# Attention outputs split into two f16 parts per head, straight from PSUM

### What does this kernel compute?

```python
q, k, v = (layernorm(h) @ w for w in (w_q, w_k, w_v))     # 128 -> 512 = 8 heads x 64
s = einsum('qhd,khd->qhk', q / sqrt(64), k)
e = exp(s - max(s))
attn = einsum('khf,qhk->qhf', v, e) / e.sum(-1)           # 512 tokens x 512
h = h + attn @ w_out + b_out                              # 512 -> 128
```

### What was edited?

The output buffer `o` in fp32 and the tasks `split` and `split_low` go. `head_output` writes the high f16 part of its head from PSUM, and then, with one instruction for each of the four chunks, the low part: sums times reciprocal minus the high part. `o_parts` becomes double-buffered by the parity of the sequence, and the transposes wait for the last head instead of for a split.

```diff
@@ -1133,7 +1133,7 @@
 
 
 FIRST_MAX = 11
-SPLIT, TURN = (2, 4, 6, 9), (13, 17, 21, 25)
+TURN = (13, 17, 21, 25)
 
 
 def background_tasks():
@@ -1141,8 +1141,6 @@
 
     tasks = [[] for _ in range(STEPS_A)]
     for c in range(CHUNKS):
-        tasks[SPLIT[c]].append(("split", c))
-        tasks[SPLIT[c] + 2].append(("split_low", c))
         tasks[8 + c].append(("v", c))
         tasks[TURN[c]].append(("turn", c))
         tasks[TURN[c] + 1].append(("turned", c))
@@ -1177,8 +1175,7 @@
         nm = m.sbuf("shift", [P, STEPS_A], F16)
         nmT = m.sbuf("shiftT", [STEPS_A, 2, P], F16)
         rec = m.sbuf("reciprocal", [P, 2, CHUNKS])
-        O = m.sbuf("o", [P, 2, CHUNKS, INNER])
-        op = m.sbuf("o_parts", [P, PARTS, CHUNKS, INNER], F16)
+        op = m.sbuf("o_parts", [P, 2, PARTS, CHUNKS, INNER], F16)
         OT = m.sbuf("oT", [P, CHUNKS, PARTS, CHUNKS, P], F16)
         psS = m.psum("psS", [P, 3, SEQ])
         psV = m.psum("psV", [P, 2, SEQ])
@@ -1190,14 +1187,14 @@
         placed = [[m.sem(f"placed{p}{g}") for g in range(GROUPS_A)] for p in range(2)]
         shift_in = [m.sem(f"shift_in{p}") for p in range(2)]
         (ones_ready, qk_full, qk_hi, qk_lo, v_full, v_hi, v_ready, max_full, max_done, shift_ready,
-         shift_turned, shiftT_ready, s_full, p_full, p_ready, p_lo, av_done, rec_ready, o_ready, o_hi, o_lo, turn_full, turn_done,
+         shift_turned, shiftT_ready, s_full, p_full, p_ready, p_lo, av_done, rec_ready, o_ready, o_hi, turn_full, turn_done,
          out_full, out_done) = (m.sem(n) for n in (
              "ones_ready", "qk_full", "qk_hi", "qk_lo", "v_full", "v_hi", "v_ready", "max_full", "max_done",
              "shift_ready", "shift_turned", "shiftT_ready", "s_full", "p_full", "p_ready", "p_lo", "av_done", "rec_ready", "o_ready", "o_hi",
-             "o_lo", "turn_full", "turn_done", "out_full", "out_done"))
+             "turn_full", "turn_done", "out_full", "out_done"))
         block = ctx.enter_context(nc.Block())
         TASKS = background_tasks()
-        AHEAD, BEHIND = ("qk", "v", "max", "shift"), ("split", "split_low", "turn", "turned", "out")
+        AHEAD, BEHIND = ("qk", "v", "max", "shift"), ("turn", "turned", "out")
 
         def schedule(engine, task, step, tasks_first=False, lag=0):
 
@@ -1231,7 +1228,7 @@
             sequence(SEQS - 1, 1, False, True)
             step(SEQS, 0, 0)
 
-            for kinds, tiles in (("split", "split_low"), range(CHUNKS)), (("turn", "turned"), (0, 1)), (("out",), (0,)), (
+            for kinds, tiles in (("turn", "turned"), (0, 1)), (("out",), (0,)), (
                     ("turn", "turned"), (2,)), (("out",), (1,)), (("turn", "turned"), (3,)), (("out",), (2, 3)):
                 for j in tiles:
                     for kind in kinds:
@@ -1318,7 +1315,7 @@
                         pe.wait_ge(turn_done, (b - 1) * CHUNKS)
                     T.transpose(turned16[0:STEPS_A, 0:P], nm[:, :], ident16[:, :]).then_inc(shift_turned, 1)
                 if kind == "turn":
-                    pe.wait_ge(o_lo, b * CHUNKS + j + 1)
+                    pe.wait_ge(o_ready, (b + 1) * HEADS)
                     if j > 0:
                         pe.wait_ge(turn_done, b * CHUNKS + j)
                     elif not (isinstance(b, int) and b >= SEQS - 2):
@@ -1327,7 +1324,7 @@
                         pe.wait_ge(out_done, b + 1)
                     for part in range(PARTS):
                         for i in range(CHUNKS):
-                            last = T.transpose(turned16[:, (part * CHUNKS + i) * P:(part * CHUNKS + i + 1) * P], op[:, part, j, i * P:(i + 1) * P], ident16[:, :])
+                            last = T.transpose(turned16[:, (part * CHUNKS + i) * P:(part * CHUNKS + i + 1) * P], op[:, p, part, j, i * P:(i + 1) * P], ident16[:, :])
                     last.then_inc(turn_full, 1)
                 if kind == "out":
                     pe.wait_ge(turn_done, b * CHUNKS + j + 1 if is_last(b) else (b + 1) * CHUNKS)
@@ -1467,14 +1464,6 @@
                     if not known(b, 2):
                         dve.wait_ge(shift_in[p], (b - p) * 8)
                     V.tensor_copy(nmT[:, p, :], turned16[0:STEPS_A, 0:P]).then_inc(shiftT_ready, 1)
-                if kind == "split":
-                    dve.wait_ge(o_ready, (b + 1) * HEADS)
-                    if not known(b, 1):
-                        dve.wait_ge(turn_full, b * CHUNKS)
-                    V.tensor_copy(op[:, HI, j, :], O[:, p, j, :]).then_inc(o_hi, 1)
-                if kind == "split_low":
-                    dve.wait_ge(o_hi, b * CHUNKS + j + 1)
-                    V.tensor_tensor(op[:, LO, j, :], O[:, p, j, :], op[:, HI, j, :], ALU.subtract).then_inc(o_lo, 1)
                 if kind == "out" and j == CHUNKS - 1:
                     dve.wait_ge(bias_added, 1)
                     dve.wait_ge(out_full, b + 1)
@@ -1484,14 +1473,20 @@
             def head_output(b, p, h):
                 dve.wait_ge(av_done, b * STEPS_A + (h + 1) * CHUNKS)
                 if h == 0 and not known(b, 2):
-                    dve.wait_ge(o_lo, (b - 1) * CHUNKS)
+                    dve.wait_ge(turn_full, (b - 1) * CHUNKS)
                 sums = psV[:, h % 2, 0:CHUNKS * (HEAD + 1)].rearrange("p (c e) -> p c e", e=HEAD + 1)
                 if not known(b * HEADS + h, 2):
                     dve.wait_ge(o_ready, b * HEADS + h - 1)
                 V.reciprocal(rec[:, h % 2, :], sums[:, :, HEAD]).then_inc(rec_ready, 1)
                 dve.wait_ge(rec_ready, b * HEADS + h + 1)
-                V.tensor_tensor(O[:, p, :, h * HEAD:(h + 1) * HEAD], sums[:, :, 0:HEAD],
-                                rec[:, h % 2, :].rearrange("p (c a) -> p c a", a=1).broadcast_to([P, CHUNKS, HEAD]), ALU.mult).then_inc(o_ready, 1)
+                here = slice(h * HEAD, (h + 1) * HEAD)
+                V.tensor_tensor(op[:, p, HI, :, here], sums[:, :, 0:HEAD],
+                                rec[:, h % 2, :].rearrange("p (c a) -> p c a", a=1).broadcast_to([P, CHUNKS, HEAD]), ALU.mult).then_inc(o_hi, 1)
+                dve.wait_ge(o_hi, b * HEADS + h + 1)
+                for c in range(CHUNKS):
+                    last = V.scalar_tensor_tensor(op[:, p, LO, c, here], sums[:, c, 0:HEAD], rec[:, h % 2, c:c + 1], op[:, p, HI, c, here],
+                                                  ALU.mult, ALU.subtract)
+                last.then_inc(o_ready, 1)
 
             def step(b, p, n):
 
```

### What does the profiler show before the change?

How to read it: one execution, slowest core, us unless ns; L and a number is a source line. 1 busy time by engine, 2 the same in 40 slices (tenths; PEclk the granted TensorE clock), 3 DMA queues, 4 the chain that set the end, 5 groups by cost and what they waited for, 6 DMA issues and landing times. The chain is left out here.

```text
span 1651.6 us, 30369 instructions
## 1 busy us (share of the span) xinstructions
PE 1399.7 (85%) x10956; PEld 779.3 (47%) x10956; DVE 1340.2 (81%) x2264; ACT 1025.8 (62%) x1359; POOL 420.0 (25%) x335
## 2 busy tenths in 40 slices
PE   0477367999999999999998689888988887769998
PEld 0333323444444444444444135554655555437776
DVE  8876769999999999999989668796778772658888
ACT  2110656666656566666665259887978897538886
POOL 7343200000000000000000347676766685200000
PEclk9988589999999999999999779999999999569999
DMA  3001231111011000011110332133113300100000
GB/s 92 16 0 41 78 47 42 28 33 33 20 26 26 21 25 27 20 26 27 25 21 1 78 77 50 31 78 78 46 35 77 78 2 2 52 1 14 13 13 13
DMA packets 64393, 58.41 MB, mean 35 GB/s; under 512 B 10320, under 2 KB 60304, under 8 KB 64272
## 3 DMA queue, kind: packets, MB, share of 16 engines
q1 hardware_dynamic: 63248, 54.64, 13.9%
q0 software_dynamic: 1024, 2.10, 0.5%
HBM read 29.25 MB, written 2.23 MB: 19 GB/s over the span
## 5 line engine op out<-in xcount | busy, mean ns | idle before, releaser
L856 PE MATMUL lstm_ps<-lstm_masked_x,routing_weight_parts 128*128 128x512 f16 x1488 | 362.7, 381 | 25.5 <-DVE lstm_masked_x L995 24.3
L929 ACT ACTIVATE lstm_gates<-lstm_ps,lstm_bias 128x1024 f32<-128x1024 f32 x248 | 272.7, 1108 | 162.4 <-PE lstm_ps L861 150.8
L1425 POOL TENSOR_TENSOR att_prob_parts<-att_prob,att_prob_parts 128x512 f16<-128x512 f32 x256 | 307.7, 1207 | 144.8 <-ACT att_prob_parts L1410 142.0
L861 PE MATMUL lstm_ps<-lstm_hidden_parts,routing_weight_parts 128*128 128x512 f16 x1344 | 326.6, 379 | 0.0
L1409 ACT ACTIVATE att_prob<-att_psS,att_prob_gain 128x512 f32<-128x512 f32 x256 | 189.7, 741 | 79.1 <-PE att_psS L1285 77.6
L856 PEld LDWEIGHTS lstm_ps<-lstm_masked_x,routing_weight_parts 128*128 128x128 f16 x1488 | 143.3, 98 | 194.5 <-DVE lstm_masked_x L995 27.6
L861 PEld LDWEIGHTS lstm_ps<-lstm_hidden_parts,routing_weight_parts 128*128 128x128 f16 x1344 | 131.5, 98 | 158.6
L1418 POOL MEMSET att_k_hi_ones<- 1x4096 f16 x2 | 7.0, 3504 | 738.9 <-POOLq L56 738.9
L1410 ACT ACTIVATE att_prob_parts<-att_psS,att_prob_gain 128x512 f16<-128x512 f32 x256 | 190.2, 743 | 0.0
L1462 DVE TENSOR_REDUCE att_max<-att_psM 128x1 f32<-128x512 f32 x256 | 163.4, 685 | 20.2 <-PE att_psM L1314 18.4
L1355 PEld LDWEIGHTS att_psV<-att_v_ones,att_prob_parts 128*128 128x128 f16 x3072 | 126.4, 99 | 87.5 <-POOL att_prob_parts L1425 40.4
(11 more groups left out here) (286 smaller groups left out, 2204.6 us busy)
## 6 DMA issues: line engine op xcount, KB each, us to landing
lstm_mask<-mask_rows SPq DMA_DIRECT2D x128, 128.0 KB, 3.9
att_q_twice<-att_qk SPq DMA_DIRECT2D x64, 128.0 KB, 2.4
att_k_parts<-att_qk SPq DMA_DIRECT2D x64, 128.0 KB, 2.4
att_q_lo_shift<-att_qk SPq DMA_DIRECT2D x32, 128.0 KB, 2.4
att_k_hi_ones<-att_qk SPq DMA_DIRECT2D x32, 128.0 KB, 2.4
scores_expert_weights<-in_Wi SPq DMA_DIRECT2D x8, 256.0 KB, 4.0
scores_expert_weights<-in_Wh SPq DMA_DIRECT2D x8, 256.0 KB, 3.8
routing_w<-in_we SPq DMA_DIRECT2D x16, 128.0 KB, 2.6
```

The lines of the kernel that those rows point to most:

```text
L856: last = T.matmul(ps[:, (n - 1) % BANKS, k, :], wp[:, e, a, g * D:(g + 1) * D], xm[:, u % 2, k, b, :], start=x == 0, stop=first and x == 2)
L861: last = T.matmul(ps[:, (n - 1) % BANKS, k, :], wp[:, e, a, GD + g * D:GD + (g + 1) * D], hp[:, e, k, b, :], start=False, stop=x == 2)
L929: A.activation(gates[:, g, :, :], ps[:, (n - 1) % BANKS, :, :], ACT.Tanh if g == CELL else ACT.Sigmoid, bias=bias[:, at:at + 1], scale=1.0 ...
L1425: nc.gpsimd.tensor_tensor(pp[:, n % 4, LO, :], prob[:, n % 4, :], pp[:, n % 4, HI, :], ALU.subtract).then_inc(p_lo, 1)
```

### How long did it take before?

| | |
|---|---|
| time, median of 3 | 1650.46 us |
| the profiled execution: time, span | 1653.38 us, 1651.6 us |
| mean granted TensorE clock, share of full | 0.932 |
| PE busy | 1399.7 us (85%) |
| VectorE (DVE) busy | 1340.2 us (81%) |
| ScalarE (ACT) busy | 1025.8 us (62%) |
| GpSimd (POOL) busy | 420.0 us (25%) |
| attention, first to last `head_output` | 975.7 to 1390.1 us |

### What was predicted before the run?

VectorE was taken to bound the value stretch, TensorE and VectorE together the maximum stretch, ScalarE the projection steps. 1650.5 + 18 - 12 - 0.3 gave about 1656 us, between 1642 and 1670.

### Did it help?

Run time went up by 0.6%.

The kernel with the change takes 1660.9 us, the median of 5 runs (1657.57 to 1662.05), against 1650.46 us: 1.006 times as long, 95% interval 1.0045 to 1.0076, so about 10 us slower.

What follows compares the result with a forecast made beforehand.

Steps and rivals of the forecast that it cites:

- the direction: Whole kernel: slower by over 0.2%, chance 0.56; within 0.2% had 0.20, faster by over 0.2% had 0.24.
- The work is even, it only moves: VectorE, per sequence: 7.3 us of casts and subtractions leave, 7.6 us come; four of eight heads end beside the row maxima.
- The price of a head: VectorE, each head's end: four 64-column subtractions at about 0.21 us each, plus the wait for the high part, about 0.95 us.
- The loss in the maximum stretch: Row maxima, 1150 to 1172 us: head period about 0.65 us longer, four heads in seven sequences, 18 us lost.
- The gain in the value stretch: 1140 to 1150 us, VectorE holding everybody up: 2.7 us of splits leave, 0.95 comes; 2 us gained in six sequences, 12 us.
- Nothing is gained in the projection steps: Projection steps, before the value stretch: ScalarE is full there, so the change gains nothing.
- TensorE as a second limit: Row maxima: TensorE busy 21.49 of 22.00 us and VectorE 19.65, so both were taken to bind.
- the way to the faster side: Row maxima TensorE's, additions hidden but 0.2 us per head (6 us); value stretch gives back 20 us: 1636 us; faster: 0.24.
- - 0.3: End of the attention stage: one split less of latency saves 0.3 us.

### Why the direction was right, and which terms missed

**The cause.** The kernel became 10.4 us slower (1650.46 to 1660.9 us) because the low parts of four heads of each sequence moved into the stretch where VectorE reduces the row maxima and sets the pace. Shown by runs: with the low parts left out at these four heads alone the kernel took 1631.8 us, 29.1 us less; left out at the other four alone, which is as much work, it took 1651.9 us, 9.0 us less; left out everywhere, 1620.6 us. So the removed split tasks are worth 30.9 us, and the added low parts cost 40.3 us, about three quarters of it in the maxima. These sums hold differences of TensorE's clock too. Where the granted clock was 1.00 in all three kernels, the low parts cost 4.7 us of a sequence, 3.8 us of it in the maxima, and the removed splits give 2.7 us back.

**The work is even, it only moves: right.** 57.6 us of casts and subtractions (the splits) left VectorE and 55.0 us of small subtractions came, beside the wait for the high part.

**The price of a head, forecast 0.95 us: measured 0.90 us.** 0.12 us is the wait for the high part and 0.78 us the four subtractions, 0.195 us from start to start. The forecast had estimated 0.21 us for one, by taking 64 columns off a row with 128. The Trainium skill's page "VectorE: DVE Perf Modes", in the section on the TRN2 errata, prices an operation from PSUM to SBUF at 120 cycles and one for each column, at 0.96 GHz; by it 64 columns are estimated at 0.19 us and 256 columns at 0.39 us. The traces agree for the time from one start to the next, 0.195 us, and 0.40 us in the run with one subtraction per head; the durations recorded are longer, 0.28 and 0.48 us.

**The loss in the maximum stretch, forecast 0.65 us per head and 18 us: the step that failed.** The forecast took the 0.3 us of VectorE's idle time in each head as room that the new work would fill. It did not fill: the same 0.30 us stands ahead of the fifth maximum with the low parts and without them. TensorE's stream is in order and its maximum products wait for VectorE through two PSUM banks, so when VectorE runs late in a head, TensorE comes late with the next products, by as much. A head got longer by all of its 0.90 us (5.83 to 6.72), and three heads by 2.69 us where VectorE's busy time grew by 2.58. The fourth head cost 1.1 to 1.2 us: 0.90 us, and a shift instruction behind the last maximum that takes 0.61 us in place of 0.36. In two sequences of the profiled execution the last four steps cost 2.8 us, 1.6 us of it with TensorE's granted clock at the lower level. In all, steps 16 to 31 lost 26.8 us. Why the idle time keeps its length was argued from the order of the streams; no run changed that order.

**The gain in the value stretch, forecast 2 us for six sequences, 12 us: 1.8 us a sequence at a granted clock of 1.00, 3.0 us on average.** The forecast set the splits that lie in this stretch, 2.7 us of VectorE, against the low part of one head, 0.95 us, and had no term for TensorE's clock. Where neither kernel fell to the lower level, in the fifth sequence, the stretch went from 9.84 to 8.06 us. With no low part at all it takes 7.16 us, so the splits cost 2.7 us there and the low part of the one head that ends in it takes 0.9 us of it back: the mechanism and both sizes were right. But 18.0 us were gained in the six sequences and not 11. The other 7 us came with the clock. The kernel before had a mean granted clock of 0.72 to 0.85 in this stretch in five of the six sequences, and it took 11.2 to 12.5 us; with the change it was 0.82 in two of six, which took 9.4 us. Windows of the four steps of ScalarE in which this stretch shows, 12 to 15 (start:end, length, busy us per engine, granted clock third from the right), the second and the fifth sequence of the kernel before:

```profile
core 0: us, PE busy (x) PEld busy (x) DVE busy (x) ACT busy (x) POOL busy (x), PEclk, DMA share, GB/s
1030.59:1041.77 11.18, 7.76 (x80) 4.77 (x77) 9.36 (x18) 6.31 (x10) 5.99 (x6) 0.85 0.59 136
1197.11:1206.95 9.84, 6.42 (x86) 4.01 (x82) 9.40 (x18) 5.95 (x10) 5.96 (x5) 1.00 0.62 143
```

and the fourth and the fifth with the change:

```profile
1146.78:1156.16 9.38, 7.72 (x79) 4.66 (x75) 8.33 (x21) 6.30 (x10) 5.49 (x6) 0.82 0.66 150
1203.78:1211.84 8.06, 6.40 (x84) 3.94 (x80) 7.62 (x19) 5.97 (x10) 5.13 (x5) 1.00 0.77 177
```

Before, the stretch at 0.85 is 1.34 us longer than the one at 1.00, and TensorE is busy for 1.34 us more in it, VectorE for no more (9.36 and 9.40 us). After the change the stretch at 0.82 is 1.32 us longer, and TensorE is busy for 1.32 us more.

**Nothing is gained in the projection steps: right.** Steps 0 to 11 differ by at most 0.02 us in the third sequence; ScalarE fills them.

**TensorE as a second limit, and the way to the faster side: wrong in this stretch.** TensorE was busy 96% of the three head periods, which looked like a limit that would hide additions of VectorE. It then stood 85% busy in a stretch 2.69 us longer, with 0.30 us more busy time: nothing was hidden. For a kernel that came out faster TensorE would have had to carry the stretch alone.

**The sum.** Forecast +18 - 12 - 0.3 = +5.7 us; the trace has +26.8 + 0.9 in the first sequence, - 18.0 - 1.3 and +1.5 where the loop turns, and with the small rest +9.7 us. Both totals came out about a third too small, for different reasons: the loss by the idle time that was no room and by the shift, the gain by the clock. That these errors partly cancelled is luck. By the sequences at a granted clock of 1.00 (52.59 us before, 54.59 us after) the change would cost an estimated 6 x 2.0 us, 3.4 us in the first sequence and -1.3 us in the last, 14 us; the kernel before stood longer at the lower level, with a mean of 0.96 over its attention against 0.97 after, and that hides some 4 us. The 1.5 us where the loop turns are the clock as well: those four steps of the fourth sequence took 10.56 us at 1.00 before, and 12.20 us at 0.86 after. Why the first four steps behind a turn of the loop take 10.5 to 11.0 us even at 1.00, and 7.8 us otherwise, was not tried.

### What carries over to other kernels?

Work removed from an engine and work added to it do not cancel by their sums: read which engine sets the pace in each stretch and price the work where it lands. Here the same small subtractions cost 3.8 us of a sequence beside the row maxima and 0.9 us elsewhere. Idle time of the pace-setting engine that another in-order engine ends, once in every period and always with the same length, is a part of the period and not room; and a neighbour busy 96% of the time proves no limit until something pushes against it. Compare a stretch only with one at the same granted clock: here the kernel before lost 7 us to the clock in one stretch beyond what the changed kernel lost there, and a gain read across that difference looks like an effect of the work that was removed.

### What did the runs show of the hardware?

A VectorE instruction that reads only SBUF can be held up for as long as a GpSimd instruction of the same moment runs. The shift of 32 columns took 0.36, 0.62 and 0.99 us in three kernels, each time ending within 0.05 us of the end of a GpSimd subtraction, and 0.18 us where none ran. The casts of the kernel before, which read SBUF too, took up to 1.38 us beside GpSimd's subtractions, and 0.42 us behind the last step, where GpSimd had ended:

```profile
1135.95 1.38 DVE L1474 CAST att_o_parts<-att_o 128x512 f16<-128x512 f32 x1
```

```profile
1391.58 0.42 DVE L1474 CAST att_o_parts<-att_o 128x512 f16<-128x512 f32 x1
```

It goes the other way too. GpSimd's subtractions took up to 1.63 us in the kernel before, 44 of 256 over 1.2 us, and 1.15 to 1.17 us with the change, where the splits are gone. A cast that started 0.02 us ahead of a subtraction took 0.41 us, and that subtraction 1.41 us. The low parts, which read PSUM and SBUF, did not show this: all 256 took 274 to 286 ns, most with GpSimd running beside them. The Trainium skill's page "SBUF — State Buffer", in the section "SBUF: two separate sides", calls the port pair that VectorE and GpSimd share "an exclusive lock", held for the whole instruction; the traces agree for the shift and for the casts.

TensorE's clock fell in stretches where TensorE waited, but not every time. In the value stretch of the kernel before it waited twice in each sequence, about 1.1 and 2.3 us, and the clock fell in five of six; with the change it waited there once, 1.53 us, and the clock fell in two of six; with no low parts it waited there once, 0.93 to 0.94 us, and the clock fell in none of the six. TensorE in the fifth sequence, before and after, both at 1.00:

```profile
1202.89 0.39 PE L1314 MATMUL att_psM<-att_k_parts,att_q_twice 128*128 128x512 f16 x1 [2.34 <-DVE att_max L1462]
```

```profile
1207.79 0.39 PE L1311 MATMUL att_psM<-att_k_parts,att_q_twice 128*128 128x512 f16 x1 [1.53 <-DVE att_max L1459]
```

That the shorter waits are why the clock fell less often fits these counts; no run tested it alone.

Behind the last maxima the change made the waits longer. After a wait of 0.80 us and two shorter ones behind the last maxima of the fourth sequence, the granted clock fell from 0.99 to 0.50, the level of 1.2 GHz (windows and TensorE's timeline of the kernel with the change; the clock is the third value from the right):

```profile
1170.00:1179.50 9.50, 7.31 (x95) 4.92 (x95) 8.05 (x18) 7.18 (x12) 6.88 (x7) 0.99 0.01 2
1179.50:1182.50 3.00, 3.00 (x31) 2.45 (x29) 0.61 (x2) 1.26 (x2) 0.38 (x1) 0.50 0.01 3
```

```profile
1176.46 0.39 PE L1311 MATMUL att_psM<-att_k_parts,att_q_twice 128*128 128x512 f16 x1 [0.80 <-DVE att_max L1459]
...
1180.09 0.63 PE L1281 MATMUL att_psS<-att_q_twice,att_k_parts 128*128 128x512 f16 x1
```

A product of 512 columns took 0.63 us in place of 0.38. It added about 1.6 us to that sequence, and the same in the seventh. In the third sequence the same three waits (0.80, 0.73 and 0.44 us) were followed by no fall. The kernel before had no wait over 0.48 us in these steps, and no fall.
